# Vision tower on one core: similarities, factorization and solve one iteration sooner, with new statement orders

## The chip, the cores and the metric

One core of a Trainium2 chip runs the whole program. The metric is the device time of the program in microseconds (us). The engines are TensorE (PE, its weight loads PEld), VectorE (DVE), ScalarE (ACT), GpSimd (POOL) and the DMA queues, which SyncE (SP) issues.

## What is computed

64 images of 96 x 96 are cut into 36 patches of 16 x 16 and embedded in 192 channels; a class token makes 37 tokens. Then comes a layer norm, an attention of 12 heads of 16 channels, and a feed-forward. All is float32. The attention solves a linear system for each image and head:

```python
r, k, v = xr @ Wr, xk @ Wk, xv @ Wv;  g = silu(xg @ Wg)
w = time_decay + tanh(xw @ decay_w1) @ decay_w2
cs = cumsum(-exp(w));  cs_b = cs + exp(w)
A  = tril((r * exp(cs)) @ (k * exp(-cs)).T) + triu((r * exp(-cs_b)) @ (k * exp(cs_b)).T, 1)
kn = k / norm(k)
P  = eye(37) + exp(clip(softplus(lucid_temp) * (kn @ kn.T), -20, 20))
y  = A @ solve(P, v)
out = groupnorm(y) * g @ Wo    # then residual, layer norm, feed-forward with gelu
```

(cs and cs_b are shifted to their middle token and clipped to 60; xw, xk, xv, xr, xg are mixes of each token with its neighbours.)

## The kernel before

The 64 images are 8 chunks of 8 (NC = 8). Each chunk has 48 pairs of systems (NSY), the two images of a pair on partitions 0 to 63 and 64 to 127. A system of 37 tokens is solved in blocks of 18 and 19. VectorE factorizes, for all systems of a chunk at once, a 19 x 19 block in 19 pivots; pivot k is two reciprocals (L1804), two outer products (L1811) and two subtractions (L1819), for two layers l. One factorization g treats the first block of chunk g and the second block (the Schur complement) of chunk g - 2 (DELAY = 2), so there are NC + DELAY = 10 factorizations and 10 solves, 0 to 9. They are the spine of the schedule.

A solve f takes the factors of factorization f: TensorE multiplies the two factors into an inverse (`inverse`, six parts), then `first_products` (two groups), `second_products` (three groups), and from f = 2 on `apply_a` (two groups), which makes y of chunk f - 2. VectorE's `second_sums(f, j)` writes the Schur complement into din_m, which factorization f + 2 reads; `first_solution` and `odd_heads` belong to chunk f - 2. ScalarE copies between them (`inverse_out`, `first_products`, `cross_products`, `keep_values`, `left_sides`, `copy_y`).

The work is a software pipeline written out by hand. Iteration i, 0 to 8, holds the embedding and layer norm of chunk c1 = i, the mixes and projections of chunk c2 = i - 1, the head products of chunk c3 = i - 2, factorization g = i - 3 and solve f = i - 4 (`iteration`, `factor_of`, `solve_of`, L287 to L296). There is one program for each engine, and each runs its statements strictly in the order written: a statement that waits on a semaphore holds all behind it on that engine.

The similarities of chunk c3 (the exponential above) come in these steps: `key_norms` (TensorE, sums of squares of k), `key_squares` (VectorE, L1751), `key_scales` (ScalarE, L1164 and L1167, log and exp), `key_normalised` (VectorE, L1755), `key_parities` (ScalarE, L1175) beside `key_slots` (GpSimd, L1580), `heads(c, "gram", d)` for d = 0, 1, 2 (TensorE, L784), `similarities(c, d)` (ScalarE, L1231 and L1232, each six or three instructions), and `bound` (VectorE, the clip at L1730 and L1732). `factor_start` (L1787, a transpose) opens a factorization, `factor_end` (L1839, L1846) closes it. Before the change, key_norms to key_parities and the gram groups stand in the iteration of c3, the gram groups at its end.

PSUM banks are given out by rings. Ring ringa has four slots for the front's products; ringh has two slots for head groups, the inverse, the products and y. A task waits until the one two (or four) places before it has been read; `ringh.add` fixes the places. DMA queue order is that of SP's program.

Behind iteration 8 comes the tail, all written by hand: the rest of the spine (factorizations 6 to 9) beside the output part of chunks 0 to 7. One chunk of it is: y and gate loaded, `square_y`, `per_head` (gvar), `normalise_y`, `gate_y`, `attention_out` (wo), `residual` (L1952), `per_token` (mean and variance), `normalise_h` (L1968), three `ffn_in` with `gelu` (L1373), `ffn_out` (proj) and `copy_out` (L1977). C_AFTER lists the tail's entries as (d1, d2, d3): d1 is the chunk whose per-head sums are made, d2 the one from wo to its variance, d3 the one in the feed-forward. An even entry i holds a solve as well.

All matrix products go through one helper, so their line is L620 (whole rows) or L621 (tiles).

Of the kernel before, what the change touches and what calls it, by code (L numbers as in the profile page):

```python
# [126 lines left out]
def vit_tower(nc, patches, chan, wtok, w1, w2a, w2b, dw1, dw2, wkvrg, wo, wfc, bfc, wproj, bproj, alphas,  # L127
# [7 lines left out]
    with ctx:  # L135
# [166 lines left out]
        C_AFTER = ((3, 2, 1), (4, 3, 2), (None, 4, 3), (5, None, 4), (None, 5, None), (6, None, 5), (None, 6, None),  # L302
                   (7, None, 6), (None, 7, None), (None, None, 7))
# [33 lines left out]
        for i in range(NC + 2):  # L337
# [6 lines left out]
            if c3 is not None and c3 < NC - 1:  # L344
                ringa.add(("kss", c3), (kmax_ready, c3 + 1))
# [7 lines left out]
            if c2 is not None:  # L353
# [9 lines left out]
                ringa.add(("g", c2), (gate_ready, c2 + 1))  # L363
            if c3 is not None and c3 < NC - 1:
                ringa.add(("v", c3, 0), (v_ready, 2 * c3 + 1))
                ringa.add(("v", c3, 1), (v_ready, 2 * c3 + 2))
# [18 lines left out]
            if c3 is not None:  # L385
                for d in range(3):
                    add_heads(c3, "gram", d)
# [18 lines left out]
        ringc.add(("kss", NC - 1), (kmax_ready, NC))  # L406
# [69 lines left out]
        def mixes_over(eng):  # L476
# [3 lines left out]
            eng.wait_ge(xs_ready, NMIX * NC)  # L480
            eng.wait_ge(ffn_prep, 1 + COEFS)
# [34 lines left out]
        def _(sp):  # L516
# [80 lines left out]
            store_y(NC - 5)  # L597
            load_at(NC - 4)
# [4 lines left out]
            for i, (d1, d2, d3) in enumerate(C_AFTER):  # L603
                f = c_solve(i)
                if f is not None:
# [3 lines left out]
                    load_y(f - DELAY)  # L609
# [7 lines left out]
        def _(pe):  # L617
# [323 lines left out]
            for i in range(NC + 1):  # L941
# [48 lines left out]
                if c2 is not None:  # L990
                    project(c2, "g")
                if c3 is not None:
# [10 lines left out]
                if c3 is not None:  # L1003
                    for d in range(3):
                        heads(c3, "gram", d)

            c, f = NC - 1, solve_of(NC + 1)
            heads(c, "fwd", 0)
            heads(c, "fwd", 1)
            heads(c, "fwd", 2)  # L1010
            heads(c, "bwd", 0)
            mixes_over(pe)
            key_norms(c)
            heads(c, "bwd", 1)
            heads(c, "bwd", 2)
            for part in range(6):
# [17 lines left out]
            for d in range(3):  # L1034
                heads(c, "gram", d)
# [44 lines left out]
        def _(act):  # L1080
# [295 lines left out]
            for i in range(NC + 1):  # L1376
                c1, c2, c3 = iteration(i)
                f = solve_of(i)
                if c3 is not None:
# [4 lines left out]
                if c3 is not None:  # L1384
                    copy_forward(c3, 2)
                nc.scalar.preload_act_table_set(LOGS)
                if c3 is not None:
                    key_scales(c3)
                if c1 is not None:
                    square(c1)  # L1390
                if f is not None:
                    keep_values(f - 1)
                    left_sides(f)
# [4 lines left out]
                if c2 is not None:  # L1398
                    decay_tanh(c2)
                if c3 is not None:  # L1400
                    key_parities(c3)
                if f is not None:
                    first_products(f, 0)
                if c2 is not None:
                    copy_k(c2)
                    decay_exp(c2)
                if f is not None:
                    first_products(f, 1)
                    second_solutions(f)
                    cross_products(f, 0)  # L1410
                if c2 is not None:
                    copy_r(c2)
                    decay_factors(c2, 0)
                    decay_factors(c2, 1)
# [4 lines left out]
                if f is not None:  # L1419
                    cross_products(f, 2)  # L1420
                if c2 is not None:
                    decayed_parities(c2, 0)
                if c3 is not None:
                    copy_v(c3)
                if f is not None:
                    copy_y(f, 0)
                    copy_y(f, 1)
                if c2 is not None:
                    decay_factors(c2, 2)
                    decay_factors(c2, 3)  # L1430
                if c3 is not None:
                    similarities(c3, 0)
# [937 lines left out]
```

## Time and profile before

| what | value |
|---|---|
| three runs | 825.29, 832.97 (median), 837.86 us |
| the profiled execution | 830.57 us, span from first to last instruction 828.8 us |
| mean granted clock of TensorE | 0.858 of full |
| busy share of the span | PE 85%, PEld 66%, DVE 70%, ACT 47%, POOL 4% |
| instructions | 28548, of them PE 12434, DVE 1752, ACT 694 |
| HBM | 25.02 MB read, 14.55 MB written, 48 GB/s over the span |

Busy times are unions of an engine's instructions. The clock has two levels, 1.2 and 2.4 GHz, and the granted clock of a stretch is its mean as a share of the higher. A row of the timeline has start, duration, engine, line, operation, tiles and count, and in brackets how long the engine was idle ahead of it and what released it.

### The profile page before, as it was taken

To read this page: it belongs to the slowest core of one execution; us is meant where nothing else is said; L and a number is where in the kernel's file an instruction comes from. 1 tells how busy PE (TensorE), PEld (TensorE's weight loads), DVE (VectorE), ACT (ScalarE), POOL (GpSimd) and SP (SyncE) were. 2 spreads that over 40 slices of the span, in tenths; PEclk is the share of its full clock that TensorE was granted. 3 is DMA by queue.
4 is the path that set the end of the run, shared out by engine and by line. 5 is a ranking of instruction groups with operands and counts; after the bars stand their busy time and mean duration, and the time that the engine had idled before them with its cause. 6 is when DMAs were issued, how large, how long until landed. Compare 5 with 4: busy or idle time off the path is not lost.

```text
span 828.8 us, 28548 instructions
## 1 busy us (share of the span) xinstructions
PE 700.9 (85%) x12434; PEld 544.3 (66%) x12434; DVE 581.1 (70%) x1752; ACT 387.8 (47%) x694; POOL 32.3 (4%) x43
## 2 busy tenths in 40 slices
PE   4988957998999898897898868699878889978967
PEld 3765634786786685685685656377656778857745
DVE  5565697898996997897897698553665488594220
ACT  1455625556646655565542643452415243452331
POOL 7000000000000000000000000000000000000000
PEclk9999976899898798898686659787889789897998
DMA  7122200200201102102210221301030003030010
GB/s 278 55 78 89 100 1 12 101 3 22 92 4 45 68 4 68 58 3 81 59 47 1 80 70 35 86 5 36 2 100 5 21 2 100 14 89 13 25 35 11
DMA packets 29476, 41.40 MB, mean 50 GB/s; under 512 B 16053, under 2 KB 25407, under 8 KB 29224
## 3 DMA queue, kind: packets, MB, share of 16 engines
q1 hardware_dynamic: 29352, 39.58, 15.0%
q8 instruction: 98, 1.61, 0.8%
q14 instruction: 26, 0.21, 0.1%
HBM read 25.02 MB, written 14.55 MB: 48 GB/s over the span
## 4 chain that ended last, share of the span: by engine, by line
PE 54%; DVE 27%; issue 8%; ACT 5%; DMA 3%; SPq 2%; DVEq 0%; ACTq 0%
PE bank L620 29%; PE bank L621 25%; DVE suo L1811 5%; DVE suo L1819 4%; DVE prod L1688 1%; DVE gm L1846 1%; DVE din_m L1863 1%; DVE at L1775 1%; DVE xs L1707 1%; ACT din_m L1231 1%; DVE pv L1878 1%; DMA yin<-y_spill 1%; SPq L542 1%; DVE rdiag L1804 1%; DMA gone_s<-in_gone 1%
## 5 line engine op out<-in xcount | busy, mean ns | idle before, releaser
L1811 DVE SCALAR_TENSOR_TENSOR suo<-suo,rdiag 128x342 f32<-128x342 f32 (+5 forms) x360 | 131.1, 406 | 0.5
L1819 DVE TENSOR_TENSOR suo<-suo 128x342 f32<-128x342 f32 (+5 forms) x360 | 108.2, 342 | 0.0
L621 PE MATMUL bank<-gm 32*32 32x19 f32 x3072 | 68.8, 223 | 23.9 <-issue 14.4
L621 PEld LDWEIGHTS bank<-gm 32*32 32x32 f32 x3072 | 66.5, 163 | 27.4 <-issue 18.6
L621 PEld LDWEIGHTS bank<-left,tx 64*64 64x64 f32 x1920 | 59.4, 138 | 8.0 <-issue 6.0
L621 PE MATMUL bank<-tx,left 64*64 64x53 f32 x1920 | 62.0, 221 | 3.0 <-ACT tat L1320 3.0
L621 PEld LDWEIGHTS bank<-tx,left 64*64 64x64 f32 x1920 | 59.3, 137 | 6.7 <-issue 6.3
L620 PE MATMUL bank<-hn,wfc_s 128*128 128x296 f32 x192 | 59.0, 465 | 5.0 <-DVE hn L1968 5.0
L621 PE MATMUL bank<-left,tx 64*64 64x38 f32 x1920 | 61.7, 228 | 0.2
L1246 ACT ACTIVATE tx<-bank,block_s 32x912 f32<-32x912 f32 (+1 forms) x28 | 28.6, 1043 | 67.5 <-PE bank L621 67.3
L620 PE MATMUL bank<-wpr_s,hact 128*128 128x192 f32 (+1 forms) x288 | 55.5, 346 | 3.3 <-ACT hact L1373 2.2
L620 PEld LDWEIGHTS bank<-hn,wfc_s 128*128 128x128 f32 x192 | 41.1, 218 | 20.8 <-issue 5.8
L620 PEld LDWEIGHTS bank<-wpr_s,hact 128*128 128x128 f32 (+1 forms) x288 | 45.4, 178 | 10.1 <-ACT hact L1373 3.6
L1804 DVE RECIPROCAL rdiag<-suo 128x1 f32<-128x1 f32 x380 | 50.9, 158 | 0.4
L1688 DVE SCALAR_TENSOR_TENSOR prod<-bank,chan_s,dx 128x296 f32<-128x296 f32 x80 | 32.2, 444 | 26.1 <-PE bank L621 26.0
L620 PE MATMUL bank<-xs,wproj_s 128*128 128x296 f32 (+1 forms) x144 | 34.7, 383 | 17.8 <-DVE xs L1707 17.8
L620 PEld LDWEIGHTS bank<-xs,wproj_s 128*128 128x128 f32 x144 | 25.3, 212 | 25.6 <-DVE xs L1707 19.5
L1231 ACT ACTIVATE din_m<-bank 32x144 f32<-32x144 f32 x96 | 38.8, 404 | 6.2 <-PE bank L621 5.6
L621 PEld LDWEIGHTS bank<-re,ke 32*64 32x64 f32 x1536 | 31.9, 151 | 14.2 <-issue 13.5
L621 PE MATMUL bank<-re,ke 32*64 32x74 f32 x1536 | 37.1, 252 | 3.5 <-ACT a L1232 3.1
L620 PE MATMUL bank<-pat,wtok_s 128*128 128x288 f32 x96 | 32.4, 500 | 7.9 <-DMA wtok_s<-in_wtok 7.9
L1373 ACT ACTIVATE hact<-bank,bfc_s 128x296 f32<-128x296 f32 x48 | 21.5, 502 | 34.0 <-PE bank L620 33.9
(188 smaller groups left out, 1217.6 us busy)
## 6 DMA issues: line engine op xcount, KB each, us to landing
at_spill<-at SPq DMA_DIRECT2D x8, 888.0 KB, 3.9
atc<-at_spill SPq DMA_DIRECT2D x8, 888.0 KB, 5.4
pat<-in_patches SPq DMA_DIRECT2D x8, 864.0 KB, 5.0
h_spill<-hbuf SPq DMA_DIRECT2D x8, 222.0 KB, 4.5
gate_spill<-th SPq DMA_DIRECT2D x8, 222.0 KB, 2.4
y_spill<-yT SPq DMA_DIRECT2D x8, 222.0 KB, 2.5
out<-osb SPq DMA_DIRECT2D x16, 96.0 KB
wproj_s<-in_wkvrg SPq DMA_DIRECT2D x1, 1152.0 KB, 8.0
```

The lines of the kernel that those rows point to most:

```text
L542: sp.dma_start(to, of).then_inc(loaded, 16)
L620: return nc.tensor.matmul(o, l, r, start=start, stop=stop)
L621: return nc.tensor.matmul(o, l, r, start=start, stop=stop, tile_position=at_tile)
L1231: a(systems(din_m[rows, 0:N1, :], 2 * d + e), head_columns(key, e, 0, N1, rows), ACT.Exp)
L1246: last = a(tx[x, :, T_X + SLOT * e:T_X + SLOT * e + N2].rearrange("p (l n) j -> p l n j", l=2), hpair(key)[x, :, 0:24 * N2].rearrange("p l ...
L1373: last = a(hact[:, f, :], cpair(key)[:, n, 0:TC], ACT.Gelu_apprx_tanh, bias=bfc_s[:, f:f + 1])
L1688: last = stt(out=prod[:, (count - 1) % 2, COLS[half]], in0=abank(key)[:, COLS[half]], scalar=chan_s[:, col:col + 1], in1=dx[:, COLS[half]] ...
L1707: tt(by_batch(xs[:, n % 2]), p, x, ALU.add).then_inc(xs_ready, 1)
L1775: nc.vector.copy_predicated(at[:, :, 2 * g:2 * g + 2, :], tri_s[:, :].unsqueeze(1).unsqueeze(1).broadcast_to([128, 4, 2, T]), hpair(key)[: ...
L1804: nc.vector.reciprocal(rdiag[:, l, k:k + 1], s_m[:, l, N2 + k, k:k + 1]).then_inc(fstep, 1)
L1811: stt(out=o_m[:, l, 0:N2 * k].rearrange("p (c i) -> p c i", i=k), in0=s_m[:, l, N2 + k, 0:k].unsqueeze(1).broadcast_to([128, N2, k]), scal ...
L1819: tt(rest, rest, o_m[:, l, 0:N2 * k].rearrange("p (c i) -> p c i", i=k), ALU.subtract).then_inc(fstep, 1)
```

## The change

Factorization and solve run one iteration sooner, and with them the similarities. key_norms, key_squares, key_scales, key_normalised and key_slots of a chunk move to the iteration of its projections (c2); key_parities, the gram groups and the similarities stand in the next one right behind its other head groups, and `bound` ahead of `factor_start`. The solve's `left_sides` for the next solve stands behind `copy_v`. With the loop holding factorizations 0 to 6 and solves 0 to 5, the tail holds factorizations 7 to 9 and solves 6 to 9, in 8 entries instead of 10. The order of statements of VectorE and ScalarE is new throughout, in the loop and in the tail. No instruction of the computation is added or left out but for table loads: ScalarE's loop preloads four tables an iteration instead of two.

```diff
         def solve_of(i):
-            return i - 4 if 0 <= i - 4 < NC + DELAY else None
+            return i - 3 if 0 <= i - 3 < NC + DELAY else None
         def factor_of(i):
-            return i - 3 if 0 <= i - 3 < NC + DELAY else None
+            return i - 2 if 0 <= i - 2 < NC + DELAY else None
-        C_AFTER = ((3, 2, 1), (4, 3, 2), (None, 4, 3), (5, None, 4), (None, 5, None), (6, None, 5), (None, 6, None),
-                   (7, None, 6), (None, 7, None), (None, None, 7))
+        C_AFTER = ((3, 2, 1), (4, 3, 2), (5, 4, 3), (6, 5, 4), (None, 6, 5), (7, None, 6), (None, 7, None), (None, None, 7))
...
             if c3 is not None:
-                for kind in ("fwd", "bwd"):
+                for kind in ("fwd", "bwd", "gram"):
                     for d in range(3):
                         add_heads(c3, kind, d)
...
-            store_y(NC - 5)
-            load_at(NC - 4)
+            store_y(NC - 4)
+            load_at(NC - 3)
...
-                    load_y(f - DELAY)
+                after = C_AFTER[i + 1][0] if i + 1 < len(C_AFTER) else None
+                if after is not None:
+                    load_y(after)
```

TensorE's loop:

```diff
                     heads(c3, "fwd", 2)
                     heads(c3, "bwd", 0)
-                    key_norms(c3)
                     heads(c3, "bwd", 1)
                 if c1 is not None:
                     mean(c1)
                 if c3 is not None:
                     heads(c3, "bwd", 2)
-                if c2 is not None:
-                    for n in range(2):
-                        mix(c2, n)
+                    heads(c3, "gram", 0)
+                if c2 is not None:
+                    mix(c2, 0)
+                if c3 is not None:
+                    heads(c3, "gram", 1)
+                if c2 is not None:
+                    mix(c2, 1)
+                if c3 is not None:
+                    heads(c3, "gram", 2)
                 if f is not None:
                     for part in range(6):
                         inverse(f, part)
...
                     project(c2, "g")
+                    key_norms(c2)
...
                     apply_a(f, 1)
-                if c3 is not None:
-                    for d in range(3):
-                        heads(c3, "gram", d)
```

ScalarE's loop, the new order in full (c1, c2, c3, f as above, without the conditions):

```python
preload TANHS; copy_forward(c3, 0); copy_forward(c3, 1); lora_tanh(c2); copy_forward(c3, 2)
key_parities(c3); similarities(c3, 0); similarities(c3, 1); similarities(c3, 2)
preload LOGS; square(c1); inverse_out(f); inverse_std(c1)
preload TANHS; first_products(f, 0); decay_tanh(c2); decay_exp(c2); first_products(f, 1); cross_products(f, 0)
copy_r(c2); copy_k(c2); second_solutions(f); decay_factors(c2, 0); decayed_parities(c2, 0); decay_factors(c2, 1)
cross_products(f, 1); gate_tanh(c2); cross_products(f, 2)
preload LOGS; copy_y(f, 0); decay_factors(c2, 2); copy_v(c3); left_sides(c3); copy_y(f, 1)
decay_factors(c2, 3); key_scales(c2); keep_values(f); decayed_parities(c2, 1)
```

VectorE's loop, the new order (U is update, R reciprocals of a pivot; n1 and n3 are the next iteration's chunks):

```python
product(c2, 0); product(c2, 1); bound(c3); factor_start(g); R18 U18 R17; mixed(c2, 0)
U17 R16 U16 R15; mixed(c2, 1); U15 R14 U14 R13 U13 R12; product(c2, 2); mixed(c2, 2); scan(c2)
U12 R11; decay_sums(c2); U11 R10 U10; product(c2, 3); clip(c2, 0); first_solution(f, 0); second_sums(f, 0)
R9; mixed(c2, 3); U9 R8 U8; first_solution(f, 1); decayed(c2, 0); R7 U7 R6
second_sums(f, 1); second_sums(f, 2); first_solution(f, 2); decayed(c2, 1); clip(c2, 1)
U6 R5 U5 R4; gated(c2); odd_heads(f, 0); key_squares(c2); decayed(c2, 2); product(c2, 4); mixed(c2, 4)
U4; normalised(c1); R3; odd_heads(f, 1); decayed(c2, 3); U3; difference(c1); R2; key_normalised(c2)
U2 R1; embedded(n1); backward_heads(n3, 0); backward_heads(n3, 1); backward_heads(n3, 2)
U1 R0; factor_end(g); centre(n1)
```

Before, `factor_start(g)` opened VectorE's iteration; product 0 and 1 stood among the first pivots, `key_normalised` behind them, `bound` behind `difference`, and of the three masked copies one stood ahead of update 1 and two behind or around factor_end.

## Rows read from the trace of the kernel before

**Rows 1.** The page: the chain that ended last, by engine.

```profile
PE 54%; DVE 27%; issue 8%; ACT 5%; DMA 3%; SPq 2%; DVEq 0%; ACTq 0%
```

**Rows 2.** Windows: window and length; busy PE, PEld, DVE, ACT, POOL; PEclk, DMA.

```profile
60.40:99.40 39.00, 34.12 (x503) 23.68 (x502) 22.27 (x48) 23.84 (x53) 1.79 (x3) 1.00 0.23 83
99.40:159.60 60.20, 44.32 (x540) 30.19 (x537) 50.93 (x162) 24.00 (x53) 1.85 (x3) 0.80 0.11 39
159.60:217.10 57.50, 53.33 (x1081) 42.57 (x1080) 53.18 (x168) 34.29 (x66) 1.85 (x3) 0.94 0.11 42
217.10:277.60 60.50, 56.53 (x1112) 44.60 (x1112) 53.26 (x168) 35.06 (x67) 1.85 (x3) 0.89 0.11 40
277.60:343.10 65.50, 58.96 (x1376) 46.38 (x1374) 56.80 (x177) 37.27 (x71) 1.85 (x3) 0.87 0.12 41
343.10:407.40 64.30, 54.83 (x1291) 43.59 (x1289) 55.72 (x173) 39.84 (x74) 1.85 (x3) 0.79 0.19 61
407.40:481.10 73.70, 61.87 (x1307) 48.74 (x1305) 59.48 (x184) 36.71 (x67) 1.52 (x3) 0.71 0.14 42
481.10:556.60 75.50, 59.89 (x1087) 44.40 (x1082) 52.39 (x157) 35.74 (x65) 1.76 (x3) 0.79 0.17 48
556.60:607.60 51.00, 45.20 (x957) 36.95 (x956) 28.99 (x79) 14.65 (x24) 0.00 (x0) 0.83 0.12 31
607.60:639.90 32.30, 23.12 (x94) 16.76 (x92) 19.16 (x76) 15.15 (x21) 0.95 (x2) 0.84 0.15 40
639.90:688.80 48.90, 42.68 (x953) 36.18 (x953) 28.39 (x80) 14.54 (x23) 0.00 (x0) 0.83 0.14 40
688.80:703.40 14.60, 14.51 (x77) 11.68 (x76) 14.49 (x64) 7.31 (x11) 0.95 (x2) 1.00 0.20 47
...
753.50:781.20 27.70, 26.60 (x688) 22.85 (x688) 5.57 (x13) 9.65 (x12) 0.00 (x0) 0.82 0.03 11
781.20:828.80 47.60, 35.61 (x171) 26.83 (x164) 6.70 (x15) 14.41 (x23) 0.00 (x0) 0.93 0.11 30
```

**Rows 3.** Timeline of VectorE, end of iteration 6: start, duration, instruction, idle before.

```profile
317.96 0.80 DVE L1688 SCALAR_TENSOR_TENSOR prod<-bank,chan_s,dx 128x296 f32<-128x296 f32 x2 [2.15 <-PE bank L621]
...
322.81 0.63 DVE L1745 TENSOR_TENSOR ke<-k_s,ex 128x456 f32<-128x456 f32 x1
...
327.41 0.24 DVE L1730 MEMSET din_m<- 32x48 f32 x2 [1.12 <-ACT a L1232]
...
328.93 0.64 DVE L1732 TENSOR_SCALAR a<-a 128x912 f32<-128x912 f32 x1
...
335.51 0.88 DVE L1775 COPY_PREDICATED at<-tri_s,bank 128x296 f32<-128x296 uint32 x2 [3.26 <-ACT at L1217]
...
338.35 2.77 DVE L1846 STREAM_TRANSPOSE gm<-suo 128x1216 f32<-128x1216 f32 x2
...
343.09 1.43 DVE L1787 STREAM_TRANSPOSE suo<-din_m 128x1216 f32<-128x1216 f32 x1
```

**Rows 4.** Timeline of TensorE, end of iteration 6; last, iteration 1.

```profile
320.30 1.48 PE L621 MATMUL bank<-kpar,kns 32*64 32x74 f32 x64 [1.74 <-DVE yT L1888]
...
324.60 5.08 PE L620 MATMUL bank<-pat,wtok_s 128*128 128x288 f32 x12
...
342.02 3.19 PE L621 MATMUL bank<-gm 32*32 32x19 f32 x180 [0.53 <-DVE at L1775]
...
46.26 3.18 PE L620 MATMUL bank<-pat,wtok_s 128*128 128x288 f32 x12
```

**Rows 5.** Timeline of TensorE, end of iteration 1, and end of the tail.

```profile
59.20 0.74 PE L621 MATMUL bank<-re,ke 32*64 32x74 f32 x32
...
789.50 1.21 PE L620 MATMUL bank<-sqc,blocks_s 128*96 128x296 f32 x4 [2.02 <-ACT hact L1373]
```

**Rows 6.** Groups by line: busy, mean ns; idle before and releasers.

```profile
L621 PE MATMUL bank<-kpar,kns 32*64 32x74 f32 x768 | 19.9, 263 | 18.7 <-ACT a L1232 14.2 <-DVE yT L1888 4.5
...
L1397 ACT ACT_TABLE_LOAD x9 | 11.5, 1283 | 0.2
```

More of the change, by code:

```diff
@@ L1002, in _ @@
                     apply_a(f, 1)
-                if c3 is not None:
-                    for d in range(3):
-                        heads(c3, "gram", d)
             c, f = NC - 1, solve_of(NC + 1)
-            heads(c, "fwd", 0)
-            heads(c, "fwd", 1)
-            heads(c, "fwd", 2)
+            for d in range(3):
+                heads(c, "fwd", d)
             heads(c, "bwd", 0)
             mixes_over(pe)
-            key_norms(c)
             heads(c, "bwd", 1)
             heads(c, "bwd", 2)
+            for d in range(3):
+                heads(c, "gram", d)
             for part in range(6):
@@ L1385, in _ @@
                     copy_forward(c3, 2)
+                    key_parities(c3)
+                    similarities(c3, 0)
+                    similarities(c3, 1)
+                    similarities(c3, 2)
                 nc.scalar.preload_act_table_set(LOGS)
-                if c3 is not None:
-                    key_scales(c3)
                 if c1 is not None:
@@ L1986, in _ @@
                 n1, _, n3 = iteration(i + 1) if i + 1 < NC + 2 else (None, None, None)
+                if c2 is not None:
+                    product(c2, 0)
+                if i == NC:
+                    clear_weights()
+                if c2 is not None:
+                    product(c2, 1)
+                if c3 is not None:
+                    bound(c3)
                 if g is not None:
                     factor_start(g)
-                    pivots(g, 18, 18)
+                    reciprocals(g, 18)
+                    update(g, 18)
                     reciprocals(g, 17)
                 if c2 is not None:
-                    product(c2, 0)
+                    mixed(c2, 0)
                 if g is not None:
@@ L2009, in _ @@
                     update(g, 15)
-                    pivots(g, 14, 14)
+                    reciprocals(g, 14)
+                    update(g, 14)
                     reciprocals(g, 13)
-                if c2 is not None:
-                    product(c2, 2)
-                if g is not None:
                     update(g, 13)
@@ L2056, in _ @@
                     first_solution(f, 2)
+                if c2 is not None:
+                    decayed(c2, 1)
+                    clip(c2, 1)
                 if i == NC:
-                    for n in range(4):
-                        mix_coefficients(n)
+                    mix_coefficients(3)
                 if g is not None:
@@ L2071, in _ @@
                 if c2 is not None:
+                    key_squares(c2)
+                    decayed(c2, 2)
+                    product(c2, 4)
                     mixed(c2, 4)
+                if g is not None:
+                    update(g, 4)
+                if c1 is not None:
+                    normalised(c1)
+                if g is not None:
+                    reciprocals(g, 3)
                 if f is not None:
                     odd_heads(f, 1)
[L2075 to L2079 removed]
+                if i == NC:
+                    mix_coefficients(4)
                 if c2 is not None:
[L2081 removed]
                     decayed(c2, 3)
@@ L2261, in _ @@
             pivots(9, 3, 3)
+            normalise_h(5)
             normalise_y(6)
```

374 lines of the change are left out of this document (157 added, 217 removed).

## The prediction

> **What bounds the kernel now.** I read the page first, then stages. TensorE is busy 85% of the span and VectorE 70% (the page's engine lines, in the table above); the chain that ended last runs on TensorE for 54% and on VectorE for 27% of it [rows 1]. Averages hide where each of them limits, so the second view is the windows, cut at the starts of the ten factorizations (the STREAM_TRANSPOSE of L1787) up to 481 us, and behind that at TensorE's entries of the tail [rows 2]. The reader is to see four kinds of stage there. Iteration 2 (60.4 to 99.4) has no factorization: VectorE works 22.3 of 39.0 us, TensorE 34.1. Iteration 3 adds factorization 0 without a solve: VectorE works 50.9 of 60.2, TensorE idles 15.9. Iterations 4 to 8 carry both, and both engines are nearly full: TensorE 53 to 62 us, VectorE 53 to 59, in 57.5 to 73.7. In the tail TensorE is the bound again, with holes where an entry has a feed-forward but no solve (607.6 to 639.9: 23.1 busy of 32.3).
>
> The third view is the timeline of the end of an iteration. VectorE waits 1.12 us for the similarities (L1730) and 3.26 for the head groups that it copies under a mask (L1775), and only then starts the next factorization at 343.09 [rows 3]. TensorE waits 1.74 us for VectorE's y copy and, in the mean of eight chunks, 14.2 / 8 = 1.8 for ScalarE's similarities, and the embedding behind these waits takes 5.08 us, at the lower clock then, where the one of iteration 1 took 3.18 [rows 4, 6]. The inverse's matmuls then start at 342.02, 1.1 us ahead of the factorization.
>
> **The change, part by part.** I sum stage by stage from the profiled execution: its span is 828.8, its time 830.57, so 1.8 us lie around the span; the median of the three runs is 832.97.
>
> *The start.* Factorization g now runs in iteration g + 2, behind `bound`, which waits for the similarities. For the first one nothing hides that: the last masked heads of chunk 0 leave TensorE at 59.9 [rows 5]; behind them come a gram group of 0.74 us (half of the 1.48), ScalarE's similarities in 6.4 (from 320.30 + 0.74 to 327.41, where `bound` had them [rows 3, 4]), and `bound` itself from 327.41 to 329.57, 2.2 us [rows 3]. That is 69.2; I take 69.6 for key_norms, key_squares and key_scales, which iteration 1 now has too. Before, it started at 99.4 [rows 2].
>
> *The steady cycle.* From the fourth `decayed` product to the start of the next factorization I lay the new order out with the old durations. Update 3, `difference`, `key_normalised`, update 2 and `embedded` take 5.3 us (an estimate, ten small operations of 0.2 to 0.7 us like those shown). The three masked copies end at 10.9 us: the first waits until 6.4 for ScalarE's copy of the third forward group, the last for mean and for its ring slot. Update 1, factor_end (0.9 + 2.77), `centre` 0.6 and two `product` of 0.8 fill VectorE to 17.6 [rows 3], while the similarities, 6.4 us behind the first gram group at 10.9, are written at 17.3. So `bound` hardly waits, and the factorization starts at 19.6 us. Before, from the end of the same product (322.81 + 0.63) to 343.09 it was 19.7 us, without the two products and `key_normalised`. The new order puts 2.2 us more work into the stretch and takes out key_squares (0.6). TensorE gets the inverse 4.2 us ahead of the next factorization instead of 1.1.
>
> For a stage with apply (65.5 us) TensorE's sum is: 65.5 less the waits 1.74, 1.8 and 0.53 (4.1 us), less 1.9 for the embedding at full clock, is 59.5 [rows 2, 4, 6]; I leave 2.0 for new waits (the ring, mean behind embedded) and take 61.5. VectorE's 56.8 busy fit into that. For stages without apply VectorE is nearer to the end: 53.2 and 53.3 busy; with 4.3 of waits, 57.5 each. The new iteration 2 is the old iteration 3 (60.2, VectorE 50.9 busy) with about 1 us more at VectorE and its waits at 4.6: 56.5. The last iteration (73.7) gains as the others do, and 1.7 more for one stall of weight preparation spread between pivots: 68.0. The seven intervals are 56.5 + 57.5 + 57.5 + 3 x 61.5 + 68.0 = 424.0, so factorization 7 starts at 69.6 + 424.0 = 493.6. Before, factorization 6 started at 481.1. The loop grows by 12.5 us, for one factorization and one solve more in it.
>
> ScalarE gets two table loads more in each iteration, 2 x 1.28 us, and left_sides is moved from the start to behind copy_v. It is busy at most 39.8 us of a stage [rows 2, 6], so I cost this at nothing; if its queue were the cover that is gone, the price is 2.6 us in each of nine iterations, 23 us. gpsimd's key_slots moves with its key; it worked 1.9 us of a stage [rows 2]. SP's queue issues the same transfers; load_y moves ahead of store_out, at a DMA share of 0.2 or less: nothing, and at most the 2 us that the last y waits.
>
> *The tail.* Until its entry 0 the old tail took 75.5 us (481.1 to 556.6 [rows 2]). The inverse starts 3.1 us earlier against the factorization, and the gram group of chunk 7 no longer stands there: 19.9 / 8 = 2.5 busy and 14.2 / 8 = 1.8 waiting for ScalarE [rows 6]. That leaves 68.1. The new entries, each from its like among the windows [rows 2]: (3,2,1) with a solve 51.0; (4,3,2) 32.3; (5,4,3) with solve 48.9 + 1.2 for chunk 5's per-head sums; (6,5,4) without solve, as the second, 32.3; solve 9 with (-,6,5) 27.7 + 6.3 for ffn_in(5); what follows, 47.6 + 7.3 for ffn_out(5), less 2.0 of waiting for y, which that now covers [rows 5]. The old entry without d2 or a solve, 14.6 us for ffn_in, per-head sums and ffn_out (688.8 to 703.4), is split here: 1.2 for the sums [rows 5], and of the other 13.4 a little under half for ffn_in's 24 matmuls, the rest for ffn_out's 48. The sum is 51.0 + 32.3 + 50.1 + 32.3 + 34.0 + 52.9 = 252.6, against 272.2 before. Factorization 8 gets the first two entries, 83.3 us, as factorization 7 did before, when VectorE worked 29.0 + 19.2 = 48.2 of them; 9 gets the next two, 82.4 us. So VectorE is not late.
>
> End of the span: 493.6 + 68.1 + 252.6 = 814.3; with 1.8, **816 us**. Bounds of the terms: intervals from 406 (VectorE with 2 to 3 us of waits) to 446 (old lengths); the tail up to 7 us better where the two entries without a solve close their 9 us holes, or 8 worse where these stay and gvar waits too.
>
> *A rule against it.* In iteration 3 TensorE ran with a granted clock of 0.80 and 15.9 us idle; in iteration 2, full of work, at 1.00, and the same matmuls took 34.1 us there and 44.3 here [rows 2]. The two levels are 1.2 and 2.4 GHz. The Trainium skill, TensorE: Matmul & The Clock Gate, Part 1: The HAM clock gate, says that the throttled state is the default and that activity releases it. By that the emptied iteration 2 could fall to the lower level altogether. This case's trace agrees only in part: the clock fell and came back.
>
> **The rivals.** (a) *The stage only moves.* All intervals keep their old length (60.2, 57.5, 60.5, 65.5, 64.3, 64.3, 73.7: 446.0) and the tail's sum holds: 69.6 + 446.0 + 320.7 + 1.8 = 838; with 4 us from the tail's holes 834. For it: TensorE's work is unchanged and it was 85% busy. Against it: the named waits at the end of each iteration.
> (b) *VectorE becomes the only bound.* 54 + 55.5 + 55.5 + 3 x 59 + 64 = 406: 798. For it: factorization and products stand back to back, and TensorE gets back clock. Against it: 59 is already TensorE's own sum.
> (c) *The similarities gate every factorization: slower.* gram waits for ring slots that VectorE frees, then ScalarE needs 6.4 us, and `bound` with all pivots stands behind it. If the group starts 4 us later than I laid out, VectorE waits 4 us in seven intervals: 838 + 28 = 866. It decides from 2 us a stage on. Against it: 7 us of factor_end, centre and products cover it.
> (d) *The clock in the filled stage.* At the lower level throughout, iteration 2's 34.1 us of matmuls become 68.2, more than the 56.5 of VectorE: 816 + 11.7 = 828. Against it speaks the granted 0.80 [rows 2]. The Trainium skill's sentence above, from TensorE: Matmul & The Clock Gate, names the mechanism.
>
> **How the numbers follow.** The forecast (808 to 826) gets 0.46, (a) 0.22, (b) 0.20, (c) 0.07, (d) 0.05. The range 797 to 838 takes in (a), most of (b) and (d). Over 2% against the median of 832.97 is below 816.3 or above 849.6, about what a measurement of this kernel can tell: half of the forecast and (b) are faster, 0.45; (c) and little else slower, 0.08; the rest, 0.47, is within 2%.
>
> **What would show it.** Right: the first factorization starts near 70 us; intervals near 57 in the early and 61 to 62 us in the later stages; the eighth starts near 494; TensorE's wait for the similarities is gone and the embedding takes some 3.2 us; the stretch behind the last loop's factorization start takes about 320 us. Wrong: VectorE waiting over 2 us for ScalarE ahead of `bound` (c); intervals as of old (a); granted clock in iteration 2 below 0.6 (d); the tail over 330 us, because its entries wait for each other's normalisations.

## The result, and the profile after

The changed kernel takes 853.48 us (median of 4 runs, 847.96 to 857.94) against 832.06 for the kernel before in the same comparison; the ratio is 1.028, with a 95% interval of 1.018 to 1.039. It is slower, as the whole interval lies above 1; whether by more than 2%, it leaves open. The time lies outside the range of 797 to 838 that was given. In the experiments below an execution counts when it is within 1.5% of the fastest of its kernel, which leaves out five of the ten executions each of r2 and r7 (with them, their medians are 837.66 and 829.23 us), so that a difference to one of these two is known to some 4 us only. The profiled execution has a span of 854.2 us. Its page, the line of busy time:

```profile
PE 715.5 (84%) x12434; PEld 556.6 (65%) x12434; DVE 583.7 (68%) x1752; ACT 407.6 (48%) x711; POOL 30.1 (4%) x43
```

The windows, cut as in [rows 2]: at the starts of the factorizations (now L1773) from 70.6 to 526.6, then at the entries of the tail.

```profile
70.60:127.90 57.30, 45.05 (x620) 32.54 (x621) 51.13 (x161) 29.99 (x58) 1.52 (x3) 0.80 0.11 41
127.90:186.30 58.40, 54.87 (x1082) 43.59 (x1081) 53.84 (x167) 37.44 (x68) 1.52 (x3) 0.91 0.12 41
186.30:248.70 62.40, 57.15 (x1187) 45.33 (x1184) 53.80 (x167) 39.34 (x70) 1.52 (x3) 0.88 0.11 39
248.70:315.20 66.50, 57.65 (x1323) 45.30 (x1327) 57.26 (x175) 39.36 (x72) 1.52 (x3) 0.88 0.16 54
315.20:385.20 70.00, 61.07 (x1359) 48.71 (x1354) 57.21 (x176) 39.49 (x72) 1.52 (x3) 0.84 0.11 39
385.20:453.30 68.10, 55.71 (x1424) 44.57 (x1420) 58.26 (x177) 38.96 (x71) 1.52 (x3) 0.80 0.18 56
453.30:526.60 73.30, 63.48 (x1242) 50.11 (x1235) 56.63 (x175) 35.09 (x67) 1.52 (x3) 0.66 0.16 44
526.60:606.50 79.90, 56.79 (x807) 42.16 (x807) 51.70 (x155) 21.59 (x35) 0.95 (x2) 0.75 0.17 39
606.50:658.70 52.20, 45.09 (x957) 36.38 (x957) 31.00 (x84) 21.80 (x32) 0.00 (x0) 0.84 0.09 28
658.70:692.00 33.30, 23.61 (x93) 17.17 (x92) 17.84 (x70) 9.70 (x15) 0.95 (x2) 0.85 0.18 41
692.00:736.80 44.80, 42.61 (x765) 35.02 (x765) 25.20 (x75) 18.78 (x26) 0.00 (x0) 0.89 0.16 43
736.80:767.20 30.40, 23.54 (x92) 17.12 (x92) 17.83 (x70) 8.96 (x14) 0.00 (x0) 0.83 0.10 24
```

Against [rows 2] the reader is to see where the 25 us come from. The first factorization starts at 70.6 instead of 99.4, as the change intends. But then seven intervals take 456.0 us, where the forecast had 424.0 and the old lengths would give 446.0. The stages do the same VectorE work as before (57.2 us in the stage from 315.2, 56.8 in the one from 277.6 before), so VectorE has no more to do than before; it waits more. And the stretch ahead of entry 0 takes 79.9 us, longer than the old 75.5, with TensorE busy for 56.8 of it. The entries behind it take 247.7, where the forecast had 252.6.

**The interval that is furthest from its forecast**, 315.2 to 385.2 (70.0 for 61.5), on each engine. `mix 4` is the group at 354.44, `lora_in` the six matmuls of bank<-xxx,w_s, `mean` the six of bank<-hbuf,means_s. TensorE first:

```profile
342.79 2.76 PE L619 MATMUL bank<-tx,left 64*64 64x53 f32 x64 [1.55 <-ACT tat L1319]
...
354.44 0.77 PE L618 MATMUL bank<-m,w2a_s 128*128 128x296 f32 x2 [0.59 <-DVE th L1753]
...
365.60 2.34 PE L618 MATMUL bank<-xxx,w_s 128*128 128x296 f32 x6 [2.74 <-DVE xxx L1662]
...
371.91 2.34 PE L618 MATMUL bank<-hbuf,means_s 128*128 128x296 f32 x6
```

VectorE in the same stage:

```profile
341.18 0.67 DVE L1849 TENSOR_TENSOR din_m<-a,bank 128x304 f32<-128x304 f32 x1
...
353.77 0.62 DVE L1753 SCALAR_TENSOR_TENSOR th<-th,bank 128x444 f32<-128x444 f32 x1
...
361.65 0.32 DVE L1874 COPY_PREDICATED yT<-odd_s,bank 128x148 f32<-128x148 uint32 x1 [3.03 <-ACT yT L1330]
...
370.85 0.87 DVE L1761 COPY_PREDICATED at<-tri_s,bank 128x296 f32<-128x296 uint32 x2 [2.92 <-PE bank L619]
```

ScalarE:

```profile
320.28 1.98 ACT L1245 ACTIVATE tx<-bank,block_s 128x912 f32<-128x912 f32 x2 [5.71 <-PE bank L619]
...
342.13 0.40 ACT L1319 COPY tat<-bank 128x288 f32<-128x288 f32 x1 [7.16 <-DVE left L1851]
...
355.69 1.73 ACT L1300 COPY left<-v 32x768 f32<-32x768 f32 x2 [0.16 <-ACT v L1140]
357.44 1.97 ACT L1304 COPY left<-a 32x912 f32<-32x912 f32 x2
359.44 1.88 ACT L1309 COPY left<-tat 32x864 f32<-32x864 f32 x2
361.34 0.28 ACT L1330 COPY yT<-bank 128x148 f32<-128x148 f32 x1
```

Read them from ScalarE. At 355.69 it starts left_sides, 5.6 us of copies that only the next solve needs, and the second y copy stands behind them: it starts at 361.34. VectorE waits 3.03 us for it (361.65), with the fourth `decayed` product, `difference` and all else behind. TensorE, which no longer has a gram group in this place, gets to lora_in before `difference` is done and waits 2.74 us (365.60). lora_in takes 2.34 us and mean 2.34; where nothing held them up (r2 below, from 224.9 to 237.0, granted clock 1.00) they take 1.27 and 1.51. VectorE waits again for the head groups, 2.92 us here and 2.94 for the next masked copy. A second chain is in the middle: second_sums(f, 0) starts at 341.18, behind update 10, product 3 and the clip. ScalarE has waited 7.16 us for it when it makes the first cross products (342.13), and TensorE waits 1.55 us for these (342.79). In the same way VectorE's `gated` (353.77) holds the bank that mix 4 needs (354.44). ScalarE itself idles for 5.71 us ahead of inverse_out (320.28), just where left_sides stood before. Of the 70.0 us TensorE is busy for 61.1 and idle for 8.9. The forecast of 61.5 meant 57.1 busy (58.96 less 1.9) and 4.5 idle (the old 6.5, less 4.1, and 2.0 for new waits). So about half of the 8.5 us too many are idle time, and the other half are matmuls that took longer.

The waits of the whole span (engine, line, what it waited for; us, times, longest):

```profile
ACT tat L1319 <- DVE left L1851: 62.6, 16, 7.2
...
DVE at L1761 <- PE bank L619: 27.6, 14, 3.4
...
DVE yT L1874 <- ACT yT L1330: 15.7, 7, 3.8
...
PE bank L618 <- DVE xxx L1662: 10.1, 6, 2.7
...
PE bank L619 <- ACT tat L1319: 7.3, 6, 1.5
...
PE bank L618 <- DVE th L1753: 6.5, 5, 2.2
...
DVE din_m L1716 <- ACT a L1231: 5.1, 2, 2.6
```

The last of these lines is the wait of `bound` for the similarities, the mechanism of rival (c): 5.1 us in two waits, less than the 15.2 us it was before. Two waits of over 2 us for ScalarE ahead of `bound` were named as a sign of (c), and they are there, in two of the seven stages; but it is not where most of the time is.

**The stretch ahead of entry 0**, TensorE's timeline:

```profile
537.59 2.29 PE L618 MATMUL bank<-sqc,blocks_s 128*96 128x296 f32 x4 [4.91 <-DVE h L1912]
...
566.69 4.26 PE L618 MATMUL bank<-z,wo_s 128*96 128x296 f32 x8 [5.88 <-DVE z L1928]
...
588.49 2.29 PE L618 MATMUL bank<-sqc,blocks_s 128*96 128x296 f32 x4 [7.88 <-ACT sqc L1337]
```

TensorE waits 4.91 us for the memsets of clear_rows, 5.88 for gate_y(1) and 7.88 for square_y(2). The last is a DMA, as ScalarE's row shows:

```profile
587.75 0.70 ACT L1337 ACTIVATE sqc<-yin 96x592 f32<-96x592 f32 x1 [7.95 <-DMA yin<-y_spill]
```

SP's load_y(2) stands behind store_y(4), which waits for odd_heads of solve 6 at 580. In the kernel before, the same three waits from 481.1 to 556.6 were:

```profile
PE bank L620 <- ACT sqc L1338: 3.0, 1, 3.0
...
PE bank L620 <- DVE h L1926: 1.9, 1, 1.9
...
PE bank L620 <- DVE z L1942: 1.6, 2, 0.9
```

They grew from 6.5 to 18.7 us, by 12.2; the stretch is 11.8 us longer than forecast.

### The profile page after: what moved, and what is told of

Read it like the earlier page. It is cut to its first block and busy times, and to the rows that moved or that the text cites. A ratio compares the mean times of both kernels' runs of the same rounds, so it can differ in the third digit from the quotient of the medians.

```text
span 854.2 us, 28566 instructions
## 1 busy us (share of the span) xinstructions
PE 715.5 (84%) x12434; PEld 556.6 (65%) x12434; DVE 583.7 (68%) x1752; ACT 407.6 (48%) x711; POOL 30.1 (4%) x43
## 5 line engine op out<-in xcount | busy, mean ns | idle before, releaser
L619 PEld LDWEIGHTS bank<-gm 32*32 32x32 f32 x3072 | 66.5, 163 | 26.5 <-issue 15.6
L619 PEld LDWEIGHTS bank<-tx,left 64*64 64x64 f32 x1920 | 59.9, 138 | 11.7 <-issue 11.2
L619 PEld LDWEIGHTS bank<-left,tx 64*64 64x64 f32 x1920 | 62.2, 143 | 6.5 <-issue 6.5
L619 PE MATMUL bank<-left,tx 64*64 64x38 f32 x1920 | 64.6, 232 | 0.0
L1230 ACT ACTIVATE din_m<-bank 32x144 f32<-32x144 f32 x96 | 39.0, 406 | 28.2 <-PE bank L619 27.6
L619 PE MATMUL bank<-re,ke 32*64 32x74 f32 x1536 | 41.0, 265 | 8.8 <-ACT at L1216 4.6
L619 PEld LDWEIGHTS bank<-re,ke 32*64 32x64 f32 x1536 | 35.6, 162 | 14.9 <-issue 14.2
L1761 DVE COPY_PREDICATED at<-tri_s,bank 128x296 f32<-128x296 uint32 x48 | 20.6, 490 | 32.9 <-PE bank L619 27.6
L1319 ACT COPY tat<-bank 128x288 f32<-128x288 f32 x24 | 9.6, 399 | 69.7 <-DVE left L1851 62.6
L1258 ACT COPY tx<-bank 128x840 f32<-128x840 f32 x20 | 17.5, 875 | 50.4 <-PE bank L619 50.4
L1864 DVE TENSOR_TENSOR pv<-tv,bank 32x256 f32<-32x256 f32 x48 | 19.7, 411 | 30.7 <-PE bank L619 30.3
```

What stands on the lines that cost most here:

```text
L619: return nc.tensor.matmul(o, l, r, start=start, stop=stop, tile_position=at_tile)
L1230: a(systems(din_m[rows, 0:N1, :], 2 * d + e), head_columns(key, e, 0, N1, rows), ACT.Exp)
L1258: nc.scalar.copy(tx[:, 24 * l:24 * (l + 1), 0:T_X].rearrange("p (b n) j -> p b n j", b=2), hpair(key)[:, :, 0:12 * T_OUT].rearrange("p b ( ...
L1319: nc.scalar.copy(tat[:, f % 2, 16 * j:16 * (j + 1), :].rearrange("p (b n) i -> p b n i", b=2), hpair(key)[:, :, 0:8 * SW].rearrange("p b ( ...
L1761: nc.vector.copy_predicated(at[:, :, 2 * g:2 * g + 2, :], tri_s[:, :].unsqueeze(1).unsqueeze(1).broadcast_to([128, 4, 2, T]), hpair(key)[: ...
L1864: last = tt(pv[rows, n, :].rearrange("p (b n) k -> p b n k", b=2), tv[rows, f % 2, n, :].rearrange("p (b n) k -> p b n k", b=2), hpair(key ...
```

## The experiments

Each ran in three rounds beside the kernel before (831.5 to 832.9 us in these comparisons). "Changed" is the kernel after the change, "both" are the edits of r2 and r4. The two columns on the right are from one profiled execution each.

| run | edits to | time, us | ratio to before | sum of the 7 intervals, us | ahead of entry 0, us |
|---|---|---|---|---|---|
| r1 changed again | - | 851.31 | 1.025 (1.018 to 1.032) | 459.5 | 76.3 |
| r2 left_sides at the start | changed | 834.07 | 1.001 (0.995 to 1.007) | 442.5 | 80.0 |
| r3 second sums earlier | changed | 848.15 | 1.019 (1.010 to 1.028) | 453.4 | 80.2 |
| r4 load_y(2) ahead | changed | 843.21 | 1.015 (1.007 to 1.024) | 459.4 | 69.5 |
| r5 + clear_rows ahead | both | 823.69 | 0.988 (0.984 to 0.992) | 444.4 | 62.4 |
| r6 + sums and gated | both | 818.68 | 0.984 (0.979 to 0.988) | 427.4 | 69.5 |
| r7 + scan and third copy | both | 825.45 | 0.992 (0.987 to 0.998) | 443.5 | 68.8 |
| r8 all edits | changed | 807.52 | 0.971 (0.967 to 0.976) | 427.5 | 62.8 |
| r9 y copy first | changed | 864.11 | 1.038 (1.031 to 1.045) | 464.9 | 78.8 |
| r10 block late | before | 849.88 | 1.021 (1.015 to 1.027) | - | - |
| r11 + gated alone | both | 820.60 | 0.987 (0.980 to 0.993) | 431.0 | 69.2 |
| r12 + table loads | all edits | 819.16 | 0.984 (0.978 to 0.990) | 432.4 | 62.4 |

**The changed kernel again** (r1). No edit.

> The changed kernel unaltered, as the yardstick for the other runs on this chip. Both theories expect 848 to 858 us. Theory A (waits in the new in-order queues, ScalarE's left_sides block and VectorE's late second sums, stretch the cycle) and its rival R (the cycle is TensorE's own work, which was not moved away) both expect the same intervals between factorization starts as in the first profile: 57, 58, 62, 66, 70, 68, 73 us, within 1.5 us each.

851.31 us; intervals 57.3, 58.2, 65.8, 66.5, 69.9, 68.4, 73.3. The third is 3.4 us longer than in the first profile, more than the 1.5 expected, the others within 0.4, and the stretch ahead of entry 0 is 3.6 shorter: so much the profiles of one kernel vary.

**left_sides at the start of the next iteration** (r2).

```diff
                 if f is not None:
+                    keep_values(f - 1)
+                    left_sides(f)
                     inverse_out(f)
...
                     copy_v(c3)
-                    left_sides(c3)
                 if f is not None:
                     copy_y(f, 1)
...
-                if f is not None:
-                    keep_values(f)
...
+            keep_values(5)
+            left_sides(6)
             inverse_out(6)
```

> keep_values and left_sides go back from behind copy_v to the start of the next iteration, ahead of inverse_out, where ScalarE idles 5 to 6 us. Theory A: VectorE's wait for the second y copy (15.7 us in all) falls below 5 us, the fourth decayed product and difference come 3 us earlier, intervals 5 to 7 shrink by 2 to 4 us each, and the time falls by 8 to 14 us against the unaltered changed kernel. Rival R: intervals within 1 us of the unaltered ones, time within 3 us.

17.2 us less than the changed kernel of the same comparison (13.7 by the median of all ten), with the same instructions on the same engines. The intervals are 55.2, 57.2, 57.8, 65.7, 65.4, 67.5, 73.7. Two of its waits:

```profile
DVE at L1762 <- PE bank L619: 18.1, 11, 3.5
...
DVE yT L1875 <- ACT yT L1330: 9.5, 4, 3.7
```

The wait for the y copy fell from 15.7 to 9.5 and not below 5, since a part of it is TensorE's apply. TensorE's wait for `difference` fell from 10.3 to 2.9 us. R falls. Theory A holds in that what stands behind the block was late, but the y copy is not the main victim. Of the 17.0 us that the seven intervals lose against r1, 8.0 are in the third (65.8 to 57.8), where there is no y copy; the last three, expected to lose 2 to 4 us each, lose 4.5 and 0.9 and gain 0.4. In the third it is decay_factors(c2, 3) that stood behind the block, and VectorE waited for it (the changed kernel, r1):

```profile
226.05 0.63 DVE L1731 TENSOR_TENSOR ke<-k_s,ex 128x456 f32<-128x456 f32 x1 [2.10 <-ACT ex L1157]
```

`difference` and so lora_in came late by it: TensorE waited 2.53 us there, and 0.33 in r2. The window from lora_in to the start of the inverse, first in r1 and then in r2:

```profile
229.40:246.70 17.30, 17.24 (x272) 12.65 (x272) 11.18 (x31) 8.93 (x22) 1.52 (x3) 0.53 0.18 71
...
224.90:237.00 12.10, 10.42 (x272) 7.64 (x272) 9.26 (x27) 7.59 (x22) 1.52 (x3) 1.00 0.42 165
```

The same 272 matmuls keep TensorE busy for 17.2 us at a granted clock of 0.53, and for 10.4 at 1.00. In the first profile of the changed kernel, behind the same wait, they took 13.2 at 0.76. Over the seven intervals TensorE's busy time is 401.3 us in r1 and 389.5 in r2. So by these two profiles 11.8 of the 17.0 us are matmuls that took longer, and only the rest is idle time.

**Second sums earlier** (r3).

```diff
                     reciprocals(g, 10)
+                if f is not None:
+                    first_solution(f, 0)
+                    second_sums(f, 0)
+                if g is not None:
                     update(g, 10)
                 if c2 is not None:
                     product(c2, 3)
                     clip(c2, 0)
-                if f is not None:
-                    first_solution(f, 0)
-                    second_sums(f, 0)
...
                     first_solution(f, 1)
+                    second_sums(f, 1)
...
-                if f is not None:
-                    second_sums(f, 1)
```

> VectorE does first_solution(f, 0) and second_sums(f, 0) ahead of update 10 and product 3, and second_sums(f, 1) right behind first_solution(f, 1). Theory A: ScalarE's wait of 62.6 us for the second sums halves, TensorE's wait of 7.3 us for the cross products goes, 1.0 to 1.5 us for each of seven iterations, time down by 5 to 10 us. Rival R: time within 3 us of the unaltered one.

3.2 us less, which lies between what both theories gave; the intervals of the ratios overlap, so by time alone it is open. The wait did go: ScalarE's fell from 62.6 to

```profile
ACT tat L1319 <- DVE left L1851: 40.6, 10, 6.0
```

and TensorE's for the cross products is out of the list, but its wait for `gated` rose from 6.4 to 10.1. A good part of what one wait gave back the next took, which is why gated was moved in the next runs. The intervals fell by 6.1 us together, but the stretch ahead of entry 0 took 80.2 us in this profile and 76.3 in that of r1.

**load_y(2) ahead** (r4).

```diff
+            load_y(2)
             store_y(NC - 4)
             load_at(NC - 3)
-            load_y(2)
```

> In SP's queue load_y(2) goes ahead of store_y(4) and load_at(5), so that it no longer stands behind a wait for solve 6. Theory B (the stage ahead of entry 0 lost its 12 us to a wait for this DMA, which the gram group used to cover): TensorE's wait of 7.9 us for square_y(2) goes, the stretch from the last loop factorization start to the first copy_out falls from 79.9 to about 72 us, time down by 7 to 9 us. Rival: the transfer is not the last to come, because gate_y(1) or the half clock holds that stretch; it falls by less than 3 us.

8.1 us less; the intervals are as in r1 (459.4 and 459.5), so it is ahead of entry 0 (69.5 for 76.3 in r1 and 79.9 in the first profile). TensorE's wait for square_y(2) is gone. Theory B holds.

**Pairs on top of both** (r5 to r7). clear_rows moved from behind pivot 17 to ahead of `bound(7)`; `gated` moved from ahead of odd_heads to ahead of `decayed(c2, 1)`, with the sums of r3; scan moved behind update 12 and the third masked copy behind update 1.

> The left_sides edit and the load_y(2) edit together, and clear_rows ahead of bound(7) instead of behind pivot 17. If both earlier gains add, the time is 838 - 8 = 830 us without the third edit. Theory C (the memsets of clear_rows hold per_head(0), 4.8 us of TensorE waiting, in a stage that TensorE's waits set): 4 to 5 us more, some 826 us, and the stretch from the last loop factorization start to the first copy_out near 66 us. Rival: the memsets are VectorE time either way and that stage is VectorE's, so the stretch stays near 70 us and the time near 830.

> left_sides and load_y(2) edits, with the earlier second sums of r3 and VectorE's gated moved from behind pivot 5 to ahead of decayed 1. Theory A: TensorE's waits for gated (2.2 us in each stage with apply, because its bank frees the place of mix 4) and for the cross products (1.5 us) go, intervals 4 to 6 fall from 65.5 and 67.5 to 62 to 64 us, time 822 to 826 us. Rival R: these waits are replaced by others, intervals within 1 us, time 828 to 832.

> left_sides and load_y(2) edits, with VectorE's scan one pivot later (behind update 12) and the third masked copy behind update 1. Theory D (VectorE's own waits of 2.5 us ahead of the scan and 1.7 to 3 us ahead of the third copy set the cycle): each interval falls by 2 to 4 us, time 812 to 822. Theory A (TensorE's chain sets it): intervals within 1 us, time 827 to 832, since TensorE does not wait for these.

r2 and r4 were not run together alone; if they add, the base is 834.1 - 8.1 = 826.0, or 829.5 with the median of all ten of r2. Against it r5 gains 2 to 6 us. In its profile the stretch ahead of entry 0 takes 62.4 instead of 69.5, and the interval before it, into which the memsets moved, 76.1 instead of 73.7 (r2). TensorE's 4.9 us for the memsets are gone, and its longest wait there is the 5.9 us for gate_y(1). That the edit gains is seen more surely in r8. r6 gains 7 to 11 us, more than was expected of theory A: the intervals with apply fall from 65.7, 65.4 and 67.5 (r2) to 62.0, 60.9 and 63.8. r7 changes nothing (825.45, intervals 443.5 for 442.5 in r2): VectorE's own waits for the scan and for the third copy cost nothing alone, so theory D falls. In these stages TensorE's chain sets the cycle.

**All edits** (r8).

> All edits of r5, r6 and r7 together. If the losses of the changed kernel are these waits and no more work, the interval sum falls from 442 to 425 to 432 us, and the time to 805 to 818, below the kernel before. If the cycle is bound by work, it stays at 822 to 830.

807.52 us, 0.971 of the kernel before. Its windows, cut at its factorization starts and at entry 0:

```profile
72.40:127.90 55.50, 47.28 (x626) 33.84 (x627) 51.18 (x161) 26.66 (x55) 1.53 (x3) 0.75 0.11 42
127.90:184.90 57.00, 53.94 (x1084) 42.95 (x1081) 53.72 (x168) 36.76 (x68) 1.52 (x3) 0.92 0.12 42
184.90:241.90 57.00, 54.23 (x1181) 43.01 (x1178) 53.63 (x168) 37.36 (x69) 1.52 (x3) 0.92 0.12 42
241.90:303.40 61.50, 54.48 (x1299) 43.29 (x1302) 56.90 (x175) 39.48 (x73) 1.52 (x3) 0.92 0.17 58
303.40:364.20 60.80, 55.82 (x1401) 44.66 (x1395) 56.89 (x175) 39.42 (x73) 1.52 (x3) 0.92 0.13 44
364.20:429.10 64.90, 57.57 (x1376) 45.66 (x1368) 57.98 (x176) 39.89 (x73) 1.53 (x3) 0.76 0.19 60
429.10:499.90 70.80, 57.92 (x1351) 47.10 (x1355) 60.47 (x180) 37.98 (x71) 1.53 (x3) 0.72 0.15 45
499.90:562.70 62.80, 51.54 (x727) 37.89 (x725) 47.19 (x149) 24.06 (x38) 0.96 (x2) 0.84 0.20 49
```

With the same instructions the intervals are 55.5, 57.0, 57.0, 61.5, 60.8, 64.9 and 70.8, where the forecast had 56.5, 57.5, 57.5, 61.5 three times and 68.0. VectorE is busy for 56.9 of 61.5 and 60.8 us. The sum, 427.5, is near the forecast 424.0, once the orders let it; the last two intervals stay 3.4 and 2.8 us above theirs, at a granted clock of 0.76 and 0.72. The sum is that of r6 (427.4), so the scan and the third copy add nothing to the cycle here either. What r8 has over r6 in time, 11.2 us, is in the profiles 6.7 in the stretch ahead of entry 0 (62.8 for 69.5), where clear_rows was moved, and 6.3 behind entry 0 (242.9 for 249.2), where no edit reached; that part was not followed up.

**The block in other places** (r9, r10). r9 is the changed kernel with left_sides behind key_scales, ahead of decayed_parities 1. r10 is the kernel before with the changed kernel's place for the block:

```diff
                 if f is not None:
-                    keep_values(f - 1)
-                    left_sides(f)
                     inverse_out(f)
...
                     copy_y(f, 0)
+                if i >= 3:
+                    left_sides(i - 3)
+                if f is not None:
                     copy_y(f, 1)
...
                     similarities(c3, 2)
+                if f is not None:
+                    keep_values(f)
...
-            keep_values(4)
...
-            left_sides(5)
```

> The changed kernel with one move on ScalarE: left_sides(c3) goes from ahead of the second y copy to behind key_scales, still ahead of decayed_parities 1. Theory A (whatever stands behind the 5.6 us block in ScalarE's order is late): VectorE's wait of 15.7 us for the y copy falls below 10, but the masked copies and the backward head groups now wait for decayed_parities 1 and the forward copies; the time falls by 0 to 8 us, to 843 to 853, less than the 14 of putting the block where ScalarE idles. Rival A1 (only the y copy behind the block mattered): the full 14 us, 836 to 840.

> The kernel before, with the change's ScalarE placement alone: left_sides between the two y copies in the iteration ahead, keep_values behind the similarities. Theory A: the second y copy comes 5 to 6 us later in the stages with apply, and the gram group behind it on TensorE too; 2 to 5 us in each of 3 to 4 stages, and less in the others: 840 to 850 us against 833. Rival R (the stage is TensorE's work): within 3 us of 833.

r9 is 12.8 us slower than the changed kernel (11 by the ratios to the kernel before), where I had expected it to be up to 8 faster. The y copy's wait fell to 7.8, but behind the block stand now decayed_parities and the forward copies, on which all head groups hang:

```profile
DVE at L1762 <- PE bank L619: 45.1, 17, 7.2
...
PE bank L619 <- ACT at L1216: 24.5, 11, 8.3
```

In the changed kernel VectorE waited 27.6 us for the head groups; here it is 45.1. So the rule is right (what stands behind the block is late) and A1 falls, but I had the size wrong. r10 is 17 us slower than the kernel before, as A said, yet only in part by the y copy. The intervals grow by 3.1, 4.9 and 4.1 us in the first three, where there is no y copy, and by 2.4, 1.5 and 2.7 behind, where VectorE's wait for the y copy rises from 2.7 to 9.4 us in all. In every stage of this kernel the similarities stand behind the block:

```profile
PE bank L621 <- ACT a L1232: 29.0, 12, 7.1
...
DVE din_m L1731 <- ACT a L1232: 23.4, 8, 7.0
```

They were 17.3 and 15.2 us before. So r10 shows the rule in another kernel, with other work behind the block than in the changed one.

**gated alone, and table loads** (r11, r12).

> left_sides and load_y(2) edits and gated moved ahead, without the earlier second sums. From the base of 837.7 - 8 = 830: if gated alone frees the place of mix 4, TensorE's wait for it (8 us in all) goes and the stages with apply fall by 2 us each: 822 to 826. If gated only helps together with the earlier second sums, because ScalarE's gate_tanh stands behind the first cross products, which wait for second_sums(f, 1): the wait moves to VectorE (it waits for th), within 3 us of 830.

> The kernel of r8 (807.5 us) with one more pair of table loads, 2 x 1.28 us, in each of the nine iterations, right ahead of the first y copy. If ScalarE's table loads are free, as forecast: within 3 us, 805 to 811. If its queue is the cover and each is paid in full: 2.6 x 9 = 23 us, 830. Theory A expects a part, where the y copy and what stands behind it come later: 2 to 8 us.

gated alone takes 5 to 9 us off the base (826.0 to 829.5), more than was expected, so it is the larger part of r6; the earlier second sums add about 2, and TensorE's 7.3 us for the cross products, which r6 lacks, are still there. In r12 one of the two lines added is

```profile
L1425 ACT ACT_TABLE_LOAD x9 | 11.5, 1283 | 0.0
```

18 loads of 1.283 us are 23.1 us of ScalarE time, and the kernel is 11.6 us slower: half of it is paid, more than the 2 to 8 us that were expected. VectorE's wait for the y copy, right behind the added pair, rises from 6.8 to 11.2 us, and TensorE's for `difference` from 5.3 to 8.5.

## Why the prediction was wrong

**The stages of the sum.** Forecast 814.3 for the end of the span, measured 854.2. The start gave +1.0 (70.6, forecast 69.6), the intervals +32.0 (456.0, forecast 424.0), the stretch ahead of entry 0 +11.8 (79.9, forecast 68.1), the rest -4.9 (247.7, forecast 252.6).

**The step that failed** is the one on ScalarE in the change part by part: "left_sides is moved from the start to behind copy_v", with ScalarE busy at most 39.8 us of a stage, "so I cost this at nothing". A share of busy time doesn't say what stands behind a block in the queue and who waits for that. The term is worth 14 to 17 us of the 37 that the forecast is off: moving the block back gives them (r2), another place costs 12.8 more (r9), and the like move in the kernel before costs 17 (r10). The larger part came as clock: the waits behind the block are short, but TensorE's matmuls behind such a wait ran slower (r1 and r2).

**The steady cycle** as laid out by hand had a length that can be reached (r8: 427.5 for the forecast 424.0), but not with the orders of the change, and seven moves that the forecast didn't know of stand behind r8, so its nearness to 816 us doesn't confirm the sum. I laid out the end of the iteration only. The middle I took over from the old order, though the change reorders that too. `gated` stands behind pivots and second_sums(f, 0) behind update 10, product 3 and the clip: these are TensorE's waits for its bank and for the cross products, worth 5 to 9 and about 2 us (r11, r6). In the interval from 315.2, where I had left 4.5 us idle in all, TensorE idles for 8.9 (2.74 + 2.3 of issue + 1.55 + 1.27 for the inverse's input + 0.59 + 0.46), and its work took 61.1 us for 57.1: that waits would also cost clock was not in the sum.

**The table loads.** I gave them nothing, with 23 us as the price if ScalarE's queue were the bound. A pair more costs 11.6 us in r12. What the pair that the change adds costs was not run, since key_scales needs its table where it stands. So what is shown is that such a pair isn't free, in a place next to its own; the forecast's time was reached with it.

**The tail.** "The gram group of chunk 7 no longer stands there", 4.3 us off the old 75.5. The 68.1 kept the stretch's other waits at their old size, and three of them grew by 12.2 us. The gram group had stood between odd_heads and square_y(2), beside the load of y of chunk 2. With it gone, TensorE waits 7.9 us for that DMA and not 3.0. The waits for clear_rows and gate_y grew by 3.0 and 4.3. I had asked what was late next only at the very end of the tail. The two edits to this stretch give 8.1 (r4) and 2 to 6 us (r5), and it takes 62.4 then, less than forecast. Behind it the two entries without a solve took 33.3 and 30.4 for 32.3, the first with a solve 52.2 for 51.0 and what follows them 87.0 for 86.9; the second with a solve took 44.8 for 50.1, and that is where the 4.9 us come from.

**The rivals.** (a) would be 446 and was passed: the intervals weren't kept, they grew. (b) never came near. (c) had the right sign, and its price of 866 brackets the result from above, but not its place: `bound` waits 5.1 us in all. The chance of 0.08 for slower was too low: the cases (a) to (d) all took the written orders for well made, and of a queue in the wrong order only the table loads were asked. (d) fell: in the filled stage the granted clock was 0.80, as before, and the stage took 57.3 us. The Trainium skill's TensorE: Matmul & The Clock Gate, Part 1: The HAM clock gate, says that activity releases the throttle; the trace agrees, as the stage with 45.1 us of matmuls in 57.3 had that 0.80.

**What held:** the start, the first two intervals (57.3 and 58.4 for 56.5 and 57.5), the 3.18 us of the embedding, TensorE's wait for the similarities, which fell from 17.3 to 2.2 us, and the tail from entry 0 on but for one entry.

**What stays open:** whether a version without the second pair of table loads can be written, what the remaining 5.9 us for gate_y(1) ahead of entry 0 would give, and why r8 is also 6.3 us shorter than r6 behind entry 0. The split of r2's gain into clock and idle time rests on one profiled execution of each kernel.

## What to carry to other kernels

Where every engine runs a written order, moving a block of work to another place is a change to all that stands behind it: list that, and who waits for it, even if the engine is half idle. A short wait of TensorE can cost more than its length, by the clock behind it. When a stage is taken away from somewhere, ask of each transfer and each chain that ran beside it what now covers it. And when a deeper pipeline comes out slower than its sums, read the waits by consumer before giving it up: a handful of small moves turned 1.025 into 0.971 here.

## What was not expected of the hardware

The same 5.6 us of ScalarE copies in a stage gave 834.1, 851.3 or 864.1 us for the program, by place alone. The Trainium skill, PSUM — Partial Sum Buffer, Engine vs sequencer instructions, says that "ScalarE/VectorE/GpSimdE queues are strict FIFO"; the traces agree: TensorE had the y products done at 356.3, and ScalarE, in the block until 361.3, copied them at 361.34. And waits cost TensorE twice: behind a wait of 2.53 us the granted clock was 0.53 for the next 17.3 us, and behind one of 0.33, for the same 272 matmuls, 1.00 (r1, r2). That a wait does it each time to the same degree is not shown: the first profile of the changed kernel had 0.76 there.
